# A scatter ring of four buffers instead of eight, and expert marks read for the last 8 tiles instead of the last 66

## The chip, the cores and the metric

One Trainium2 chip, and the program runs on one of its cores. The metric is the device time of one execution in microseconds (us). Three runs of the kernel before took 974.16, 974.37 and 975.75 us; the median is 974.37 us.

## The reference, cut to what matters

The model is one layer of a language model tower: a token embedding with graph features, a long convolution, and a mixture of experts (FFN). The change touches only the last one. In its core (B = 64 batches of S = 128 tokens, D = 192 channels, E = 8 experts, F = 768 hidden units, each token goes to its two best experts):

```
h  = tok(...)                                  # [64, 128, 192]
h  = h + conv(layernorm(h))
xf = layernorm(h).reshape(-1, 192)             # 8192 tokens
topk_vals, topk_idx = top_k(xf @ Wr.T, 2)
w  = softmax(topk_vals)
for each expert e:  y_e = gelu(xf @ Wi[e].T + bi[e]) @ Wo[e].T + bo[e]
out = h + sum over the token's two experts of  w_k * y_e
```

The kernel does not compute all experts for all tokens. It gathers, for each expert, the tokens that chose it, computes them, and adds the weighted result to the token's row of the output in DRAM. Each row of the output is thus added to twice, by two different experts.

## The kernel before, in words

The first half (some 500 us) makes h, the routing and the tables of row numbers. It writes h to `out`, the normalized rows to a DRAM table `xtab_d`, and each expert's weights, split in two bf16 parts, to `blob_d`.

The expert stage is a loop over NT = 72 tiles, q = 0 to 71. A tile is two blocks of 128 tokens of one expert (63 tiles) or one block (9 tiles, at the fixed places q = 3, 11, 20, 29, 38, 46, 54, 62 and 71; the list `TILES`). Which expert a tile belongs to is known only at run time. Tiles of one expert mostly stand side by side. Five engines work as a pipeline, each with its own instruction queue:

- GpSimd (POOL) issues the indirect DMAs. `fetch(q)` (line 582) gathers the input rows of tile q, one DMA for each block, into one of RX = 6 buffers. `add_rows(q)` (line 603) scatters the result rows of tile q to `out` with an add in the DMA, one DMA for each block. In turn q of its loop it issues `fetch(q + 5)` and then `add_rows(q - 2)`; so between the scatters of two neighbouring tiles stand the gathers of one later tile.
- ScalarE (ACT) splits the rows (`row_hi`, line 1018) and computes GELU from PSUM (lines 1030 and 1031).
- VectorE (DVE) computes the other half of the split, copies transposed rows, splits the hidden values (line 1440, counted by the semaphore `hid`), and in `bias_out(q)` adds the bias and scales the result by the routing weight into `yo[:, q % RY]` (lines 1450 and 1454). It then counts `yo_ready`.
- TensorE (PE) runs the up and down projections (lines 831 to 835, and 850 to 852) and transposes.
- SyncE (SP) reloads the weight buffers from `blob_d` where the expert changes (lines 502 and 505), two buffers, each in two DMAs.

Two orders matter for the change. First, two adds of the same output row must not be in flight together. A token appears at most once in one expert, so tiles of one expert never meet on a row; tiles of different experts can. `add_rows(q)` therefore always waits until the scatters of tile q - 2 have landed. Whether it also waits for those of tile q - 1 is decided by a number: VectorE compares the experts of neighbouring tiles (lines 1389 to 1395) and writes into `late` a semaphore value that is the one for q - 1 if the expert changed, and the one for q - 3, which is long reached, if not. POOL reads this number into a register with `value_load` in `landed_in_front` (line 589), twice for each tile, and waits for it (line 598; the profile shows the count that follows the wait, line 599). This is done from tile MARKED = 6 on. Tiles 1 to 5 always wait for the tile in front. The semaphores are `scat[h][q % 2]`, for block h.

Second, `yo` is a ring of RY = 8 results. `bias_out(q)` waits until the scatters of tile q - RY have landed before it writes.

Of the kernel before, what the change touches and what calls it, by code (L numbers as in the profile page):

```python
# [25 lines left out]
NT = FULLS + SINGLES  # L26
# [16 lines left out]
FIRST = 3  # L43
AHEAD = 5
RX = 6
RY = 8
TG = 16
TB = B // TG
PICKS = 2 * TB
# [6 lines left out]
C3 = TWO_PI - C1 - C2  # L56
MAGIC = 12582912.0
SPARE = 2 * TS
MARKED = 6
LATE = NT - MARKED  # L60


def tile_order():

    order, single = [], 0
    for full in range(FULLS + 1):
        for _ in range(SINGLE_AFTER.count(full)):
            order.append((2 * FULLS + single, 1))
            single += 1
        if full < FULLS:  # L70
            order.append((2 * full, 2))
    return order


TILES = tile_order()


def blocks(q):
    return range(TILES[q][1])


def block_of(q, h):
    return TILES[q][0] + h
# [6 lines left out]
def landed_by(h, q):  # L90

    return 16 * sum(TILES[k][1] > h for k in range(q, -1, -2))


assert len(TILES) == NT and 2 * FULLS + SINGLES == NC
assert MARKED % 2 == 0 and min(landed_by(h, MARKED - 3) for h in range(2)) > 0


def tower(nc, t, out):
# [3 lines left out]
    with ctx:  # L103
        def sb(name, shape, dt=fp32):
            return ctx.enter_context(nc.sbuf_tensor(name, shape, dt))

        def sem(name):
            return ctx.enter_context(nc.semaphore(name))
# [14 lines left out]
        def after(eng, semaphore, value):  # L123

            if not isinstance(value, int) or value > 0:
                eng.wait_ge(semaphore, value)
# [31 lines left out]

        cst = sb("cst", [128, 128 + 128 + 256 + 128 + 1 + NC + 2 * TG + 2 * LATE])
        held_from = cst[0:1, 641 + NC + 2 * TG:641 + NC + 2 * TG + 2 * LATE].rearrange("p (h k) -> p h k", h=2)  # L160
        powers = cst[:, 641 + NC:641 + NC + 2 * TG].rearrange("p (k g) -> p k g", k=2)
# [107 lines left out]
        eid = sb("eid", [1, NT], i32)  # L269
        marks = sb("marks", [1, 3, LATE])  # L270
        late = sb("late", [1, 2, LATE], i32)
        expert_row = sb("expert_row", [1, 2, NT])
# [15 lines left out]
        def carve_h(n):  # L288
            at_h[0] += n
            assert at_h[0] <= D * B  # L290
            return flat[:, at_h[0] - n:at_h[0]]
# [3 lines left out]
        hl = [carve_h(FC * TS // 2).bitcast(bf16).rearrange("p (f n) -> p f n", f=FC) for _ in range(W3)]  # L295
        yo = carve_h(RY * 2 * D).rearrange("p (a h d) -> p a h d", a=RY, h=2)
        xg_f = blob[:, 0:RX * XROW].rearrange("p (a h x) -> p a h x", a=RX, h=2)
# [85 lines left out]
        scat = [[sem(f"scat{h}{a}") for a in range(2)] for h in range(2)]  # L383
# [164 lines left out]
        @block.gpsimd  # L548
        def _(pool):
            def gathers(i):  # L550
                p = i % 2
                if i > 0:
                    pool.wait_ge(ev_in[1 - p][0], 16 * Q * ((i - 1) // 2 + 1))
                after(pool, emb_t, i - 1)
                for b in range(Q):
                    pool.indirect_dma_start(emb_g[:, p, b, :], None, t["word_emb"],  # L556
                                            bass.IndirectOffsetOnAxis(ap=ids_i[:, 0, i * Q + b:i * Q + b + 1], axis=0)).then_inc(emb_in[p], 16)
                after(pool, gvec, i - 1)
                for j in range(GRAPHS):
                    if j == 2:  # L560
                        pool.wait_ge(emb_in[p], 16 * Q * (i // 2 + 1))
                    elif i > 0:
                        pool.wait_ge(ev_in[1 - p][j + 1], 16 * Q * ((i - 1) // 2 + 1))
                    for b in range(Q):
                        pool.indirect_dma_start(ev_g[:, p, j, b, :], None, t["word_emb"],  # L565
                                                bass.IndirectOffsetOnAxis(ap=ids_i[:, 1 + j, i * Q + b:i * Q + b + 1], axis=0)).then_inc(ev_in[p][j], 16)

            pool.wait_ge(ids_in, 16)
            for i in range(NQ):
                gathers(i)  # L570


            for c in range(D0 // CC, NCH):
                k = c * CC - D0
                pool.wait_ge(conv_read, c + 1)
                nc.gpsimd.tensor_copy(rest_h[:, :, k:k + CC], Hs[:, :, c * CC:(c + 1) * CC]).then_inc(rest_done, 1)

            def fetch(q):
                after(pool, hid, q - RX + 1)
                for h in blocks(q):  # L580
                    c = block_of(q, h)
                    pool.indirect_dma_start(xg_f[:, q % RX, h, :], None, xtab_d,  # L582
                                            bass.IndirectOffsetOnAxis(ap=id_g[:, c:c + 1], axis=0)).then_inc(xg_in[q % RX], 16)

            def landed_in_front(h, q):

                if q < MARKED or TILES[q - 1][1] <= h:
                    return landed_by(h, q - 1)
                return pool.value_load(late[0:1, h, q - MARKED:q - MARKED + 1], min_val=landed_by(h, q - 3), max_val=landed_by(h, q - 1))  # L589

            def add_rows(q):

                before = [landed_in_front(h, q) for h in range(2)] if q > 0 else None
                for h in range(2):
                    if q > 1:
                        after(pool, scat[h][q % 2], landed_by(h, q - 2))
                    if q > 0:
                        after(pool, scat[h][(q - 1) % 2], before[h])
                        pool.sem_inc(pool_turn, 1)  # L599
                pool.wait_ge(yo_ready, q + 1)  # L600
                for h in blocks(q):
                    c = block_of(q, h)
                    pool.indirect_dma_start(out, bass.IndirectOffsetOnAxis(ap=id_s[:, c:c + 1], axis=0), yo[:, q % RY, h, :], None,  # L603
                                            compute_op=ALU.add).then_inc(scat[h][q % 2], 16)


            pool.wait_ge(xrow_out, 16 * NG)
            pool.wait_ge(w_out, 16 * E)
            pool.wait_ge(ids_done, 1)
            for q in range(FIRST):  # L610
                fetch(q)
            pool.wait_ge(h_out, 16 * (NG + 1))
            fetched = FIRST
            for q in range(NT):
                while fetched < min(NT, q + FIRST + 1 + min(q // 2, AHEAD - FIRST)):
                    fetch(fetched)
                    fetched += 1
                if q >= 2:
                    add_rows(q - 2)
            for q in range(NT - 2, NT):  # L620
                add_rows(q)
# [419 lines left out]
        def _(dve):  # L1041
# [125 lines left out]
            def split_lo(e):  # L1167
                dve.wait_ge(w_hi, e + 1)
                hi_up, lo_up, _, hi_down, lo_down, _ = parts(blob)
                v.tensor_tensor(lo_up, wst[:, 0:WI], hi_up, ALU.subtract)  # L1170
                v.tensor_tensor(lo_down, wst[:, WI:WE], hi_down, ALU.subtract).then_inc(w_lo, 1)
# [216 lines left out]
            raw = bank[1][0:1, :]  # L1388
            v.tensor_copy(marks[:, 0, :], raw[:, NT - LATE:NT])
            fence()  # L1390
            v.tensor_tensor(marks[:, 1, :], raw[:, NT - LATE - 1:NT - 1], marks[:, 0, :], ALU.not_equal)
            fence()
# [50 lines left out]
            def bias_out(q):  # L1443

                w, x, n = q % W3, q % RY, TILES[q][1]
                if q >= RY:
                    for h in blocks(q - RY):
                        dve.wait_ge(scat[h][q % 2], landed_by(h, q - RY))
                dve.wait_ge(down, q + 1)
# [79 lines left out]
```

## Time and profile before

| | |
|---|---|
| median of three runs | 974.37 us |
| time of the profiled execution | 975.75 us |
| its span (first to last instruction) | 973.5 us |
| PE busy | 847.8 us (87%) |
| DVE busy | 647.8 us (67%) |
| ACT busy | 526.6 us (54%) |
| POOL busy | 625.7 us (64%) |
| scatters, line 603 | 135, 222.9 us busy, mean 1651 ns |
| gathers of the stage, line 582 | 135, 142.4 us busy, mean 1055 ns |

The span is the time between the first and the last recorded instruction; the execution's own time is 2.25 us longer. Busy is the time in which an engine executed; between two DMA issues of POOL the profile shows 0.30 us in which it does not count as busy. The page's second part cuts the span into 40 slices of 24.3 us and gives each engine's busy share in tenths, 9 being 90% or more. The expert stage begins in the 21st slice.

### The profile page before, as it was taken

The numbers are of one execution on the slowest core, as the hardware profiler recorded it, in microseconds if no ns is written. First come the engines' busy times: TensorE is split into PE (matmuls) and PEld (weight loads), VectorE is DVE, ScalarE is ACT, GpSimd is POOL, SyncE is SP. The second block draws the span as 40 slices with busy tenths as digits, with TensorE's granted clock in tenths as the row PEclk, the third lists the DMA queues.
The fourth block names the chain that finished last, engine by engine and source line by source line (L and its number), as shares of the span: only waits on it lengthen the run. The fifth ranks groups of instructions, "written<-read, shape, count | busy, mean of one in ns | idle before, by whom it ended". The sixth has DMA issues, their size and how long they took to land. (4 is left out here: it accounts for less than half of the span.)

```text
span 973.5 us, 23050 instructions
## 1 busy us (share of the span) xinstructions
PE 847.8 (87%) x7352; PEld 804.5 (83%) x7352; DVE 647.8 (67%) x2149; ACT 526.6 (54%) x1284; POOL 625.7 (64%) x538
## 2 busy tenths in 40 slices
PE   3969899899997839995579999999999999999995
PEld 2859898898997738984359999999999999999994
DVE  3167866777678474987946666666666666667663
ACT  1222213312233134669847777777777778777773
POOL 6777777777777600100046687878878788787886
PEclk9957555665567658998579999999999999999998
DMA  7438557375574439981947465964866475333444
GB/s 243 137 81 261 184 156 238 120 237 185 155 258 135 137 87 265 245 261 33 229 160 209 79 155 109 252 148 92 226 158 152 88 189 112 56 59 59 63 58 46
DMA packets 100749, 148.82 MB, mean 153 GB/s; under 512 B 13459, under 2 KB 80454, under 8 KB 98614
## 3 DMA queue, kind: packets, MB, share of 16 engines
q1 hardware_dynamic: 61446, 85.48, 28.4%
q0 software_dynamic: 38208, 51.88, 27.0%
q10 hardware_dynamic: 1008, 10.34, 2.9%
q8 instruction: 49, 0.80, 0.3%
q14 instruction: 38, 0.31, 0.1%
HBM read 109.33 MB, written 38.33 MB: 152 GB/s over the span
## 5 line engine op out<-in xcount | busy, mean ns | idle before, releaser
L1030 ACT ACTIVATE Hs<-bank,U 128x256 bf16<-128x256 f32 (+1 forms) x432 | 211.0, 488 | 115.7 <-PE bank L835 115.7
L603 POOL DMA_INDIRECT out<-Hs,id_s x135 | 222.9, 1651 | 63.2 <-issue 47.6
L565 POOL DMA_INDIRECT ev_g<-in_word_emb,ids_i x192 | 189.6, 987 | 58.5 <-issue 57.0
L582 POOL DMA_INDIRECT blob<-xtab_d,id_g x135 | 142.4, 1055 | 123.4 <-DVEq L1416 82.2
L1440 DVE TENSOR_TENSOR Hs<-Hs 128x512 bf16<-128x512 f32 (+1 forms) x216 | 142.3, 659 | 112.1 <-ACT Hs L1031 111.0
L1031 ACT ACTIVATE Hs<-bank,U 128x256 f32<-128x256 f32 (+1 forms) x432 | 213.5, 494 | 0.0
L850 PE MATMUL bank<-U,Hs 128*128 128x192 bf16 x810 | 199.8, 247 | 0.0
L852 PE MATMUL bank<-U,Hs 128*128 128x192 bf16 x810 | 198.7, 245 | 0.0
L851 PE MATMUL bank<-U,Hs 128*128 128x192 bf16 x810 | 198.4, 245 | 0.0
L831 PE MATMUL bank<-wst,U 128*128 128x256 bf16 (+1 forms) x432 | 115.4, 267 | 4.2 <-DVE wst L1427 4.2
L832 PE MATMUL bank<-wst,U 128*128 128x256 bf16 (+1 forms) x432 | 115.3, 267 | 0.0
L834 PE MATMUL bank<-wst,U 128*128 128x256 bf16 (+1 forms) x432 | 115.3, 267 | 0.0
L833 PE MATMUL bank<-wst,U 128*128 128x256 bf16 (+1 forms) x432 | 115.3, 267 | 0.0
L835 PE MATMUL bank<-wst,U 128*128 128x256 bf16 (+1 forms) x432 | 115.3, 267 | 0.0
L672 PE MATMUL bank<-cs,ev_g 128*128 128x1 f32 x384 | 91.4, 307 | 5.8 <-DMA ev_g<-in_word_emb,ids_i 5.8
L673 PE MATMUL bank<-cs,ev_g 128*128 128x1 f32 x384 | 92.4, 310 | 0.0
L672 PEld LDWEIGHTS bank<-cs,ev_g 128*128 128x128 f32 x384 | 84.2, 271 | 6.1 <-DMA ev_g<-in_word_emb,ids_i 6.1
L673 PEld LDWEIGHTS bank<-cs,ev_g 128*128 128x128 f32 x384 | 85.6, 275 | 0.0
L556 POOL DMA_INDIRECT emb_g<-in_word_emb,ids_i x64 | 65.7, 1027 | 22.0 <-issue 19.2
L851 PEld LDWEIGHTS bank<-U,Hs 128*128 128x128 bf16 x810 | 79.4, 98 | 0.0
L850 PEld LDWEIGHTS bank<-U,Hs 128*128 128x128 bf16 x810 | 78.7, 97 | 0.0
L852 PEld LDWEIGHTS bank<-U,Hs 128*128 128x128 bf16 x810 | 78.5, 97 | 0.0
(230 smaller groups left out, 1642.8 us busy)
## 6 DMA issues: line engine op xcount, KB each, us to landing
U<-blob_d SPq DMA_DIRECT2D x22, 771.0 KB
U<-blob_d SPq DMA_DIRECT2D x22, 672.0 KB
adj_s<-in_adj SPq DMA_DIRECT2D x48, 256.0 KB, 8.2
ev_g<-kpad_d SPq DMA_DIRECT2D x24, 512.0 KB, 5.8
wst<-in_wsrc SPq DMA_DIRECT2D x8, 1344.0 KB
blob_d<-blob ACTq DMA_DIRECT2D x7, 1443.0 KB, 5.5
xtab_d<-U SPq DMA_DIRECT2D x4, 1552.0 KB, 16.2
out<-Hs SPq DMA_DIRECT2D x4, 1536.0 KB, 12.8
```

What stands on the lines that cost most here:

```text
L565: pool.indirect_dma_start(ev_g[:, p, j, b, :], None, t["word_emb"], bass.IndirectOffsetOnAxis(ap=ids_i[:, 1 + j, i * Q + b:i * Q + b + 1], ...
L582: pool.indirect_dma_start(xg_f[:, q % RX, h, :], None, xtab_d, bass.IndirectOffsetOnAxis(ap=id_g[:, c:c + 1], axis=0)).then_inc(xg_in[q % ...
L603: pool.indirect_dma_start(out, bass.IndirectOffsetOnAxis(ap=id_s[:, c:c + 1], axis=0), yo[:, q % RY, h, :], None, compute_op=ALU.add).then ...
L672: mm(bank[3][:, k:k + 1], ev_g[:, p, j, b, 0:D0], cs[:, p, k:k + 1], start=True, stop=True)
L673: last = mm(bank[3][:, 16 + k:17 + k], ev_g[:, p, j, b, D - 128:D], cs[:, p, k:k + 1], start=True, stop=True)
L831: mm(ps, hi[:, a], x0, start=True, stop=False)
L850: mm(ps, hh[w][:, f, n], hi[:, c], start=f == 0, stop=False)
L851: mm(ps, hh[w][:, f, n], lo[:, c], start=False, stop=False)
L852: last = mm(ps, hl[w][:, f, n], hi[:, c], start=False, stop=f == FC - 1)
L1030: f(hh[w][:, d, 0:width(q)], ps, ACT.Gelu, bias=bi[:, d:d + 1])
L1031: last = f(hf[w][:, d, 0:width(q)], ps, ACT.Gelu, bias=bi[:, d:d + 1])
L1440: last = v.tensor_tensor(hl[w][:, c:c + 2, 0:width(q)], hf[w][:, c:c + 2, 0:width(q)], hh[w][:, c:c + 2, 0:width(q)], ALU.subtract)
```

## The change

`RY` becomes 4. The marks are kept for the last `LATE = 8` tiles only (q = 64 to 71); `MARKED` is gone. `add_rows(q)` for every q below 64 waits for the landing of tile q - 1, whatever its expert. The registers for the last 8 tiles, 2 x 8 of them, are read in one go, after the gathers of the first three tiles are issued and before the loop. The host's constant array and VectorE's four operations for the marks shrink with LATE.

```
-RY = 8
+RY = 4
...
-MARKED = 6
-LATE = NT - MARKED
+LATE = 8
...
-            def landed_in_front(h, q):
-
-                if q < MARKED or TILES[q - 1][1] <= h:
-                    return landed_by(h, q - 1)
-                return pool.value_load(late[0:1, h, q - MARKED:q - MARKED + 1], min_val=landed_by(h, q - 3), max_val=landed_by(h, q - 1))
-
             def add_rows(q):
 
-                before = [landed_in_front(h, q) for h in range(2)] if q > 0 else None
                 for h in range(2):
                     if q > 1:
                         after(pool, scat[h][q % 2], landed_by(h, q - 2))
                     if q > 0:
-                        after(pool, scat[h][(q - 1) % 2], before[h])
+                        after(pool, scat[h][(q - 1) % 2], held[h, q] if (h, q) in held else landed_by(h, q - 1))
                         pool.sem_inc(pool_turn, 1)
...
             for q in range(FIRST):
                 fetch(q)
+            held = {(h, NT - LATE + k): pool.value_load(late[0:1, h, k:k + 1], min_val=landed_by(h, NT - LATE + k - 3), max_val=landed_by(h, NT - LATE + k - 1))
+                    for h in range(2) for k in range(LATE)}
             pool.wait_ge(h_out, 16 * (NG + 1))
```

## Rows read from the trace of the kernel before

**Rows 1.** The page, parts 1 and 6: busy time, and the up loads' count.
```profile
PE 847.8 (87%) x7352; PEld 804.5 (83%) x7352; DVE 647.8 (67%) x2149; ACT 526.6 (54%) x1284; POOL 625.7 (64%) x538
...
U<-blob_d SPq DMA_DIRECT2D x22, 771.0 KB
```

**Rows 2.** Expert stage: us, busy of PE, PEld, DVE, ACT, POOL, clock, DMA share, GB/s.
```profile
560.00:810.00 250.00, 245.82 (x2740) 231.98 (x2738) 168.21 (x428) 185.30 (x512) 195.86 (x146) 1.00 0.66 157
810.00:940.00 130.00, 127.82 (x1422) 120.77 (x1420) 88.11 (x218) 96.84 (x266) 103.05 (x77) 1.00 0.42 65
```

**Rows 3.** POOL's timeline, tiles 58 and 59: start, length, what, idle before.
```profile
902.93 1.62 POOL L603 DMA_INDIRECT out<-Hs,id_s  x1 [0.30 <-issue]
904.85 1.59 POOL L603 DMA_INDIRECT out<-Hs,id_s  x1 [0.30 <-issue]
906.75 1.02 POOL L582 DMA_INDIRECT blob<-xtab_d,id_g  x1 [0.30 <-DMA out<-Hs,id_s]
908.07 0.98 POOL L582 DMA_INDIRECT blob<-xtab_d,id_g  x1 [0.30 <-issue]
909.35 1.62 POOL L603 DMA_INDIRECT out<-Hs,id_s  x1 [0.30 <-issue]
```

**Rows 4.** VectorE's timeline: tile 58's result is ready, tile 62's begins.
```profile
885.88 0.70 DVE L1454 TENSOR_SCALAR Hs<-Hs,wk 128x192 f32<-128x192 f32 x2
...
910.30 0.35 DVE L1450 TENSOR_TENSOR Hs<-bank,U 128x192 f32<-128x192 f32 x1
```

**Rows 5.** The end: POOL's last scatter.
```profile
966.38 1.55 POOL L603 DMA_INDIRECT out<-Hs,id_s  x1 [0.31 <-issue]
```

**Rows 6.** The chain that ended last: a scatter from its issue's start to landing.
```profile
947.13 3.66 DMA out<-Hs,id_s
...
960.80 3.38 DMA out<-Hs,id_s
```

**Rows 7.** Line 599 behind tile 27: the count ends with its wait; ns, start.
```profile
L599 POOLq EVENT_SEMAPHORE  x1: 2080/2080/2080, 705.8 to 705.8; - x1
```

**Rows 8.** Tiles 27 and 28, a wait that the marks ask for: POOL's timeline.
```profile
701.03 1.60 POOL L603 DMA_INDIRECT out<-Hs,id_s  x1 [0.30 <-issue]
...
708.63 1.62 POOL L603 DMA_INDIRECT out<-Hs,id_s  x1 [2.91 <-DVE Hs L1454]
```

**Rows 9.** Tiles 12 and 13, one gather between them: POOL's timeline.
```profile
604.15 1.58 POOL L603 DMA_INDIRECT out<-Hs,id_s  x1 [0.30 <-issue]
...
607.35 1.66 POOL L603 DMA_INDIRECT out<-Hs,id_s  x1 [0.30 <-issue]
```

**Rows 10.** SP's timeline: weight loads at 675 us, and the last one.
```profile
675.14 6.93 SPq L502 DMA_DIRECT2D U<-blob_d  x2
...
809.66 0.34 SPq L505 DMA_DIRECT2D U<-blob_d  x1
```

**Rows 11.** Tiles 8, 9 and 25: POOL's timeline.
```profile
577.91 1.59 POOL L603 DMA_INDIRECT out<-Hs,id_s  x1 [0.30 <-issue]
...
582.49 1.62 POOL L603 DMA_INDIRECT out<-Hs,id_s  x1 [0.30 <-issue]
...
685.57 1.78 POOL L603 DMA_INDIRECT out<-Hs,id_s  x1 [0.30 <-issue]
```

**Rows 12.** Line 599 when tiles 8 and 24 had landed.
```profile
L599 POOLq EVENT_SEMAPHORE  x1: 42/42/42, 584.7 to 584.7; - x1
...
L599 POOLq EVENT_SEMAPHORE  x1: 43/43/43, 686.8 to 686.8; - x1
```

**Rows 13.** POOL's groups, 560 to 810 us: busy, mean, idle before them.
```profile
L603 POOL DMA_INDIRECT out<-Hs,id_s x73 | 120.1, 1645 | 32.2 <-issue 26.3 <-DVE Hs L1454 5.0 <-DMA out<-Hs,id_s 0.9
```

**Rows 14.** Two reads of marks, from the chain that ended last.
```profile
953.99 0.28 POOLq L589
...
954.53 0.28 POOLq L589
```

**Rows 15.** POOL's timeline: the first scatter of all.
```profile
518.85 1.81 POOL L603 DMA_INDIRECT out<-Hs,id_s  x1 [3.67 <-DVE Hs L1454]
```

More of the change, by code:

```diff
@@ L95 @@
 assert len(TILES) == NT and 2 * FULLS + SINGLES == NC
-assert MARKED % 2 == 0 and min(landed_by(h, MARKED - 3) for h in range(2)) > 0
+assert all(TILES[q][1] == 2 for q in range(NT - LATE - 1, NT - 1))
 def tower(nc, t, out):
```

## The prediction

> **What bounds the kernel now.** I read the page first. PE is busy 87% of the span and looks like the bound, and its granted clock is 1.00 (the upper level, 2.4 GHz) through the expert stage [rows 1, 2]. The stage by itself tells more: from 560 to 940 us PE is busy 98% of the time, POOL 78 to 79% [rows 2]. But POOL's timeline shows what that 79% hides. In a quiet stretch a tile is scatter 1.62, scatter 1.59, gather 1.02, gather 0.98 and four times 0.30 us between issues: from 902.93 to 909.35, 6.42 us, with nothing in it but the unavoidable 0.30 [rows 3]. So POOL issues without a pause, at the same pace as PE, and it is late: tile 58's result was ready at 885.88 + 0.70 = 886.6 [rows 4], and its scatter started at 902.93 [rows 3], 16.3 us or two and a half tiles later. In the last tiles, where no gathers are left, POOL needs only two scatters a tile and catches up, but it still ends last: its last scatter starts at 966.38 [rows 5], and the chain that ended last consists of scatters and their landings [rows 6]. I conclude that until tile 63 both engines are at their limit, and that any microsecond that POOL loses there comes out at the end, because it has no pause to make it up in. The kernel after will tell whether that is so.
>
> **When the new wait costs something.** Tiles 6 to 63 are 58 tiles that will now all wait for the tile in front. I read line 599 tile by tile: 17 of them waited already (tile 11 the first, tile 63 the last), so 41 waits are new: 26 before 810 us and 15 after. What one costs follows from two numbers.
>
> The first is how long a scatter takes to land: 3.66 and 3.38 us from the start of its issue [rows 6], thus about 1.9 us after the issue's end (3.5 less 1.6). The second is how long after the landing the next scatter can start. Tile 27's last landing released the count at 705.8 + 2.08, thus at 707.8 or 707.9 [rows 7], and tile 28's scatter began at 708.63 [rows 8]: 0.8 us. Together a waiting tile starts at the earliest 2.7 us after the end of the scatter in front. But two gathers stand in between, and they already take 0.30 + 1.02 + 0.30 + 0.98 + 0.30 = 2.9 us [rows 3]. Where the DMA queues are quiet the wait is over before POOL gets to it. It costs nothing, by a margin of 0.2 us. That is the cover, and it fails in two cases.
>
> Case one, a single gather in between, where the later tile is a single one. Of the new waits these are tiles 13, 22 and 31. Tile 12's last scatter ended at 605.73 and tile 13's first began at 607.35, 1.6 us later [rows 9]; it will be 2.7, so 1.1 us for each, **3.3 us** in all if nothing else delays the landing.
>
> Case two, a landing delayed by the weight loads. SP loads the up half of an expert 22 times, 771 KB each, and the down half as often [rows 1]; the loads come in clusters (two queued from 675.14 on), and the last is issued at 809.66 [rows 10]; the DMA rate is 157 GB/s before 810 us and 65 after [rows 2]. In the loaded stretch landings come late. Tile 8's last scatter ended at 579.50 and had landed only at 584.7 [rows 11, 12], while tile 9's started at 582.49; with the wait it cannot start before 584.7 + 0.8, 3.0 us later. Tile 24 landed at 686.8 [rows 12] and tile 25 had started at 685.57 [rows 11]: 2.0 us. The price of the 23 new waits of this stretch that are not in case one is bounded so. From below nothing: if a load's end decides when everything behind it lands, POOL loses the time once, and the next wait that it has anyway is shorter by as much; a shift of 3 us would be taken back at the next of the 12 old waits. From above I take what those old waits cost in the same stretch: the 73 scatters there had 32.2 us idle in front of them [rows 13], of which 73 x 0.30 = 21.9 is the normal gap, which leaves 10.3 us for 12 tiles, 0.86 each, and 23 x 0.86 = 19.8 us. I take 14.7 us, three quarters of it, 0.64 each: near the upper end, because that row is of the very same wait, and a little under it, because a POOL that has waited has no older scatters in the queue behind which the next would land late. After 810 us the 15 new waits cost 0.
>
> **The edits with no price.** The 16 register reads before the loop: two reads are 954.53 - 953.99 = 0.54 us apart [rows 14], so 8.6 us for POOL's queue, which runs ahead of its engine while the six first gathers are issued. If none of it were covered the first scatter would come up to 3.4 us late; if all of it, 0. I take 0, since POOL was idle for 3.67 us in front of its first scatter [rows 15]. The reads that go from the loop stood beside POOL's issues and give nothing, save some tenths at the tail, where one pair stands in the chain [rows 14]. VectorE's four mark operations get shorter under a wait for PE. The ring of four: `bias_out(q)` now waits for tile q - 4. Tile 62's began at 910.30 [rows 4], and tile 58's last scatter, issued at 904.85 [rows 3], landed about 3.5 us later, at 908.4. So even now the shorter ring would just not be felt. As soon as POOL falls back 2 us further it will be: VectorE then stands in front of `bias_out`, behind it the copies that PE needs for its next tile, and PE is slowed to POOL's pace. This costs nothing more as long as POOL is the slower one, since three results always lie ready for it.
>
> The Trainium skill, in "DMA: Bandwidth & Descriptors", section "Anatomy of one DMA — SWDGE (gpsimd) path", has a fixed cost of about 2.0 us for each DMA issued by GpSimd, most of it the receipt of the write, and adds the bytes at 436 GB/s; for a scatter of 98,304 bytes that is an estimate of 2.2 us. Counted from the issue's end, this would bring the next start to 3.0 us, over the 2.9 of the gathers, and each of the 38 new waits behind two gathers would cost 0.1 us, some 4 us more than my sum. This case's rows give about 1.9 us from the issue's end [rows 6], and I keep to them.
>
> **Sum.** 3.3 + 14.7 = 18.0 us, all of it on POOL's chain. The profiled execution took 975.75 us, so 993.75; it lies 1.38 us above the median of the runs, and against the median this is **992.4 us**.
>
> **The rivals.** (1) The delays are absorbed. The landings stay where the loads put them, old waits give the new ones back, and only case one and the tail remain: 0 to 3 us, 974 to 977 us. For it: 12 old waits lie among the new. Against: with the ring of four, PE and with it the loads move along with POOL, so they don't stand still.
> (2) The ring of four makes PE the bound. VectorE's late `bias_out` also delays the reload of the down weights, which waits for it, and at each of the 10 changes of expert PE waits some 3 us for a load (two queued loads occupied SP's queue for 6.93 us [rows 10]). 10 x 3 us beyond the forecast would be 1022 us; half of it, 1007. For it: the loads' slack is unknown once PE is held. Against: POOL has three tiles in hand.
> (3) Faster. The two scatters of a tile take 1.62 and 1.59 us [rows 3] and the last one, with no read beside it, 1.55 [rows 5]. If reading the marks is what costs these 0.07 + 0.04 us, POOL wins them on each of 58 tiles, 6 us, and this decides as soon as the new waits cost less than 6 us in all: with case one only, 974.4 + 3.3 - 6.4 = 971 us. Against: the gap between issues is 0.30 with reads and without.
> (4) That nothing changes because all tiles waited already is excluded: tile 9 was issued before tile 8 had landed [rows 11, 12].
>
> **How the numbers follow.** Forecast 0.70 (its own range 980 to 1004), rival one 0.13, rival two 0.12, rival three 0.05. The range 977 to 1006 leaves out most of rival one and three and the upper half of rival two, some 2 in 10. A difference under 0.2%, 1.9 us, cannot be told from none here. Slower by more than that: the forecast, rival two and a part of rival one, 0.86. The same: most of rival one, 0.10. Faster: 0.04.
>
> **What the changed profile would show.** Right: in front of POOL's first scatters before 810 us the idle time is well over 0.30 in some 20 of the new tiles, and after the last load it is 0.30; line 1450 waits for scatters; PE's busy share in the stage falls from 98% to about 94% with its clock at 1.00; tiles 13, 22 and 31 start no sooner than 2.7 us after the scatter in front. Wrong: a POOL that never idles but ends no later (rival one or three), idle time in the quiet stretch too (then the 0.2 us of margin were not there), or POOL waiting for line 1454 with PE waiting for loads (rival two). A granted clock below 1.00 in the stage would break the sum at any size of the waits.

## The result and the profile after

The changed kernel takes 1001.71 us (median of 4 runs, 999.98 to 1002.37), the kernel before beside it 975.06 us. The two medians lie 26.7 us apart. The ratio is 1.0287, with an interval of 1.0251 to 1.0323: slower by some 28 us, as the spans of the two profiled executions say too (1001.5 - 973.5). All 21 recorded executions of the changed kernel lie at 999.58 to 1009.65 us, with a median of 1004.26. Here and below a ratio rests on every execution outside the chip's slower state (one of e3, at 1013.60 us, is left out by that), so it need not be the quotient of the medians. I had forecast 992.4 us, slower by 18, with a range of 977 to 1006. The direction and the place were as forecast; the size of one term was not, and one step held by a narrow margin only.

The head of the page after:

```profile
span 1001.5 us, 22727 instructions
PE 853.1 (85%) x7352; PEld 805.2 (80%) x7352; DVE 643.3 (64%) x2149; ACT 526.7 (53%) x1284; POOL 623.6 (62%) x538
```

The two stretches of the expert stage by windows, cut where tile 44's first scatter starts (839.90; before, it is 812.56). The columns are those of [rows 2], and the last line is the first stretch of the kernel before, cut at the same tile:

```profile
560.00:840.00 280.00, 258.25 (x2821) 240.78 (x2819) 169.88 (x436) 190.95 (x527) 198.54 (x148) 0.99 0.60 143
840.00:968.00 128.00, 124.96 (x1382) 116.46 (x1380) 84.86 (x214) 93.92 (x258) 99.70 (x75) 1.00 0.39 59
```

```profile
560.00:812.50 252.50, 248.32 (x2769) 234.38 (x2767) 169.39 (x430) 187.80 (x519) 197.81 (x147) 1.00 0.67 157
```

Of the 28.0 us of longer span 27.3 have come up by the end of the first stretch (839.90 - 812.56). There PE's busy share fell from 98% to 258.25 / 280 = 92%; in the second it is still 98%. POOL does the same work in both kernels, 198.5 us after and 197.8 before, so what was added is idle time. The groups of the changed kernel show where (busy, mean, idle in front), for the two stretches:

```profile
L595 POOL DMA_INDIRECT out<-Hs,id_s x74 | 126.1, 1704 | 59.2 <-issue 42.0 <-DMA out<-Hs,id_s 14.2 <-DVE Hs L1448 3.0
...
L595 POOL DMA_INDIRECT out<-Hs,id_s x38 | 62.3, 1639 | 17.3 <-issue 16.1 <-DVE Hs L1448 1.2
```

Line 595 is the scatter, line 603 before. In the loaded stretch 59.2 us stand idle in front of 74 scatters. The normal gap of 0.30 takes 22.2 of them, which leaves 37.0, where the kernel before had 10.3 [rows 13]. The 74th is tile 44's first, with 0.30 in front of it. The difference, 26.7 us, is nearly the whole loss. In the quiet stretch the same working gives 17.3 - 11.4 = 5.9 us, where the kernel before had 15.1 - 11.1 = 4.0 in front of its 37 scatters from 810 to 938 us.

Single tiles show the mechanism. First tiles 8 and 9, in the changed kernel's POOL timeline:

```profile
578.34 1.59 POOL L595 DMA_INDIRECT out<-Hs,id_s  x1 [0.30 <-issue]
...
586.42 2.08 POOL L595 DMA_INDIRECT out<-Hs,id_s  x1 [3.84 <-issue]
```

And the instruction in POOL's sequencer that holds the wait (line 591 is line 599 before; the wait is in its length, in ns):

```profile
L591 POOLq EVENT_SEMAPHORE  x1: 4719/4719/4719, 580.9 to 580.9; - x1
```

Tile 8's last scatter ended at 579.93, landed at 580.9 + 4.7 = 585.6, and tile 9's began 0.8 us later. The idle time says "issue" because the profile finds no engine that released it; the wait for the landing stands in the sequencer. Before, tile 9's scatter had started at 582.49 [rows 11]. The waits that were there before gave something back. Tile 28 in the changed kernel:

```profile
726.68 1.02 POOL L581 DMA_INDIRECT blob<-xtab_d,id_g  x1 [0.30 <-issue]
728.00 0.98 POOL L581 DMA_INDIRECT blob<-xtab_d,id_g  x1 [0.30 <-DMA out<-Hs,id_s]
729.28 1.63 POOL L595 DMA_INDIRECT out<-Hs,id_s  x1 [0.30 <-issue]
```

It starts right behind its two gathers, with 0.30 idle where it had 2.91 [rows 8]. POOL came later, and tile 27's last scatter landed 1.9 us behind its issue's end this time, where before it had taken 5.2. And a quiet tile, 57 to 58, is a copy of [rows 3], 929.74 - 923.31 = 6.43 us, although it now waits:

```profile
923.31 1.62 POOL L595 DMA_INDIRECT out<-Hs,id_s  x1 [0.30 <-issue]
...
928.45 0.98 POOL L581 DMA_INDIRECT blob<-xtab_d,id_g  x1 [0.30 <-issue]
929.74 1.62 POOL L595 DMA_INDIRECT out<-Hs,id_s  x1 [0.31 <-issue]
```

I read both timelines tile by tile, as the gap from the end of one tile's last scatter to the start of the next tile's first, and took the differences. The last scatter starts 994.38 - 966.38 = 28.0 us later:

| part | us |
|---|---|
| tiles 13, 22 and 31, one gather in front | +3.8 |
| the other 23 new waits up to tile 43 | +27.0 |
| the 12 old waits up to tile 43 | -7.5 |
| the 15 new waits from tile 44 on | +1.9 |
| the scatters' own length (225.5 against 222.9 us busy) | +2.6 |
| first scatter later (519.53 against 518.85) | +0.7 |
| the rest (waits of tiles 1 to 5, old ones from 44 on, the tail) | -0.5 |

### The profile page after: what moved, and what is told of

It is laid out like the page before. It is cut to its first block and busy times, and to the rows that moved or that the text cites. A ratio compares the mean times of both kernels' runs of the same rounds, so it can differ in the third digit from the quotient of the medians.

```text
span 1001.5 us, 22727 instructions
## 1 busy us (share of the span) xinstructions
PE 853.1 (85%) x7352; PEld 805.2 (80%) x7352; DVE 643.3 (64%) x2149; ACT 526.7 (53%) x1284; POOL 623.6 (62%) x538
## 5 line engine op out<-in xcount | busy, mean ns | idle before, releaser
L595 POOL DMA_INDIRECT out<-Hs,id_s x135 | 225.5, 1670 | 88.6 <-issue 64.2
L581 POOL DMA_INDIRECT blob<-xtab_d,id_g x135 | 138.3, 1025 | 128.1 <-DVEq L1410 82.7
L1444 DVE TENSOR_TENSOR Hs<-bank,U 128x384 f32<-128x384 f32 (+1 forms) x72 | 38.3, 532 | 89.9 <-DMA out<-Hs,id_s 74.6
```

## The experiments

All are compared with the kernel before, run beside them on the same chip, at 976.3 to 976.6 us.

**The ring alone (e1).** `-RY = 8`, `+RY = 4` in the kernel before.

> The kernel before with RY = 4 and nothing else; the marks stay for all tiles from 6 on. Theory A (the added waits of POOL are the whole loss; the ring only couples VectorE to POOL): VectorE waits for scatters at line 1450 a few times, but POOL stays the engine that never pauses, so 975 us, within 1 us of the kernel before. Theory B (the ring is a part of the loss, because a VectorE that stands in bias_out also delays what POOL waits for): 977 to 980 us, with POOL's gathers or scatters waiting for VectorE more often than before.

Measured: 976.77 us, ratio 1.0004 (0.9993 to 1.0015). This is what theory A said. VectorE's waits for scatters hardly exist in its trace (total, times, longest):

```profile
DVE Hs L1450 <- DMA out<-Hs,id_s: 3.1, 6, 1.6
```

**The waits alone (e2).** `-RY = 4`, `+RY = 8` in the changed kernel.

> The changed kernel with RY = 8: the 41 new waits and the 16 reads ahead of the loop, but the old ring. Theory A: the same as the changed kernel, 1000 to 1003 us. Theory B: the ring's share comes back; the new waits after 810 us and the gaps with more than 0.82 us between landing and scatter cost some 4 us in the changed kernel, so 996 to 998 us. Theory C (a large ring lets PE and the weight loads run ahead on their own clock, so that late landings stay at fixed instants and the old waits give part back): 985 to 995 us.

Measured: 1006.15 us (999.80 to 1014.08), ratio 1.0318 (1.0278 to 1.0357). The loss is whole without the ring of four; theories B and C, by which it would be smaller with the old ring, are refuted. What I had not expected is a spread of 14 us, so I measured the changed kernel again, in five rounds.

**The changed kernel again (e5).**

> The changed kernel as it is, as the yardstick on this chip. By its first runs 1000 to 1002 us. It is here because e2 and e3, which have the ring of eight, spread over 997 to 1014 us. Theory D (the ring of four holds PE and its weight loads to POOL's pace and so fixes at which instant of a tile a load falls; it narrows the spread and costs nothing): the spread stays under 5 us. If the spread is a matter of the chip: 997 to 1014 us here too.

Measured: 1007.70 us (997.05 to 1011.14), ratio 1.0304 (1.0262 to 1.0345). Theory D falls: the spread comes with the waits, with either ring. The four runs behind the first median happened to lie close together; all 21 of the changed kernel there spread over 10 us already. But the ring does change how the stage runs. These are rows of the view of waits, of VectorE and PE in the changed kernel (total, times, longest), and then VectorE's in e2:

```profile
DVE Hs L1444 <- DMA out<-Hs,id_s: 74.6, 33, 6.5
...
PE bank L808 <- DVE wst L1417: 23.2, 18, 3.3
```

```profile
DVE wst L1416 <- ACT wst L1012: 19.3, 11, 4.4
...
DVE Hs L1444 <- DMA out<-Hs,id_s: 1.5, 5, 0.3
```

With four results in the ring VectorE stands in front of `bias_out` for 74.6 us in all. With eight it does not (1.5 us); there it stands in front of a row that ScalarE has not got yet, because POOL's gathers are late. Both are only the place where the rest of the kernel waits for POOL, and the time is the same.

**Only the loaded stretch, only the quiet stretch (e3, e4, e8).** In the kernel before:

```
-                if q < MARKED or TILES[q - 1][1] <= h:
+                if q < MARKED or 6 <= q < 44 or TILES[q - 1][1] <= h:      # e3; e8 is e3 with RY = 4
+                if q < MARKED or 44 <= q < 64 or TILES[q - 1][1] <= h:     # e4
```

> The kernel before (RY = 8, marks read in the loop), except that tiles 6 to 43, the stretch with weight loads, always wait for the tile in front: 26 new waits. If the loss is made by the loads' late landings: as much as e2, less at most 1 us. If every new wait costs the same (an issue path after a wait of 0.6 us or so): 26/41 of e2's loss, some 17 us, 992 us.

> The kernel before, except that tiles 44 to 63, where no weights are loaded, always wait for the tile in front: 15 new waits, each behind two gathers. If two gathers cover an undisturbed landing: 975 us, no more than 1 us above the kernel before. If every new wait costs the same: 15/41 of the loss, some 10 us, 985 us.

> e3 (waits for all of tiles 6 to 43, marks elsewhere) with RY = 4. Theory D: the spread of e3 (997 to 1014 us) closes up and the median comes down from 1011 to that of the changed kernel, 1000 to 1002 us. Without theory D: as e3, 1005 to 1012 us. If the ring adds a loss of its own beside the waits: above e3.

Measured: e3 1011.08 us, ratio 1.0314 (1.0265 to 1.0363); e8 1003.18 us (1000.02 to 1006.36), ratio 1.0267 (1.0240 to 1.0293); e4 977.79 us, ratio 1.0012 (0.9997 to 1.0027). The 26 waits among the loads make the whole loss, the 15 others none that can be told from nothing. The kernels of e3 and e8 still read their marks in the loop, so the 16 reads ahead of it have no part in the loss either. A price per wait is refuted. The kernels e2, e3, e5 and e8 have intervals that overlap; e8's narrower spread would fit theory D, but e5 speaks against it, so whether the ring has a share in the spread stays open.

**No weight loads (e6, e7).** In the kernel before (e6) and in the changed one (e7) the reloads go, so that both buffers keep their first weights; the results are computed with these.

```
-                with sp.If(e != held):
-                    load_up(e, w)
-                with sp.Else():
-                    sp.sem_inc(wi_in[w], 16)
+                sp.sem_inc(wi_in[w], 16)          # and the same for load_down and wo_in
```

> The kernel before without any reload of weights in the expert stage: both buffers keep the weights they start with, so the output is not the reference's; all else is as it was. It is the yardstick for e7. Every theory: a little faster than the kernel before, since the 12 old waits of the loaded stretch cost 10.3 us there and, undisturbed, only the ones behind one gather or none cost anything; 965 to 973 us.

> The changed kernel, also without any reload of weights. If the loss is made by landings that the loads delay: only the three tiles behind a single gather pay, 3.8 us in the changed kernel's trace, so 3 to 6 us above e6. If the waits cost something by themselves (the issue after a wait, the ring, the reads ahead of the loop): more than 10 us above e6.

Measured: e6 976.91 us, ratio 1.0010 (0.9994 to 1.0027); e7 975.22 us, ratio 0.9999 (0.9982 to 1.0016). Without loads the 41 new waits add nothing to the time. But two things came out other than expected. e6 is no faster than the kernel before, and e7's time lacks even the 3.8 us of the tiles behind one gather. The scatters of tile 64's first block and of the last tile tell why. Of e6 (line 595) and e7 (line 587):

```profile
931.37 1.58 POOL L595 DMA_INDIRECT out<-Hs,id_s  x1 [0.30 <-issue]
...
946.13 1.95 POOL L595 DMA_INDIRECT out<-Hs,id_s  x1 [2.78 <-DVE Hs L1446]
...
967.49 1.55 POOL L595 DMA_INDIRECT out<-Hs,id_s  x1 [0.30 <-issue]
```

```profile
936.83 1.58 POOL L587 DMA_INDIRECT out<-Hs,id_s  x1 [0.30 <-DVE Hs L1440]
...
965.02 1.55 POOL L587 DMA_INDIRECT out<-Hs,id_s  x1 [0.30 <-issue]
```

e7's POOL is 5.5 us behind e6's at tile 64 and ends no later. e6 takes 36.1 us from there to the last scatter and stands waiting for VectorE's results (2.78 us at 946.13); e7 takes 28.2. Where POOL never waits for results this way takes 26.5, as in the changed kernel:

```profile
967.87 1.58 POOL L595 DMA_INDIRECT out<-Hs,id_s  x1 [0.30 <-issue]
...
994.38 1.55 POOL L595 DMA_INDIRECT out<-Hs,id_s  x1 [0.31 <-issue]
```

So the last eight tiles hold a cushion of some 9 us. In the kernel before tile 64 starts at 939.47:

```profile
939.47 1.58 POOL L603 DMA_INDIRECT out<-Hs,id_s  x1 [0.30 <-issue]
```

That is 8.1 us behind e6, and 966.38 - 939.47 = 26.9: the loads had used up the cushion, to 0.4 us, before the change came.

**One half of the loads (e11, e12).** The changed kernel with the reloads of the up halves alone (e11) or of the down halves alone (e12); the edit is that of e7 for the other half.

> The changed kernel with the reloads of the up halves (771 KB each) and none of the down halves, so the output is not the reference's. Theory E (the loss is made by the down loads, which VectorE's bias_out releases right when POOL issues the next scatter): under 8 us above the kernel before. Theory F (any load that falls on a scatter delays it, in the measure of its bytes): half of the loss, 10 to 15 us, 986 to 991 us. Theory G (it needs up and down load queued together to delay a landing by more than the 2.9 us of the gathers): under 8 us here and in e12.

> The changed kernel with the reloads of the down halves (672 KB each) alone. Theory E: most of the loss, over 15 us. Theory F: half of it, 10 to 15 us. Theory G: under 8 us, and e11 as well. Some microseconds may be hidden in each of the two by the last tiles, where POOL catches up, as e7 showed: there POOL was 5.5 us later than in e6 at tile 64 and ended no later.

Measured: e11 981.96 us, ratio 1.0076 (1.0046 to 1.0106); e12 984.34 us, ratio 1.0085 (1.0059 to 1.0112). Theory E falls, as the down loads alone make neither most of it nor much more than the up loads. To judge F and G the cushion must be taken out, so I compare where tile 64 starts, in e11 and e12:

```profile
945.03 1.58 POOL L591 DMA_INDIRECT out<-Hs,id_s  x1 [0.30 <-issue]
```

```profile
948.47 1.58 POOL L591 DMA_INDIRECT out<-Hs,id_s  x1 [0.30 <-issue]
```

Behind e7 (936.83, no loads) this is 8.2 us for the up loads, 11.6 for the down loads, and 31.0 for both (967.87). By F it would be 15 or 16 each, by G close to nothing each. It lies between: each load alone delays landings, and both together by 11 us more than the sum. (By the times alone, 5.3 and 7.7 us above the kernel before, the condition set for G is met; the last tiles hide the rest.) These are single traces, and e11's ten times spread over 11 us, but the landings themselves agree: read from the wait behind each of tiles 6 to 43, the latest comes 4.2 us after the issue's end in e11 and 4.8 in e12, while in the changed kernel four come 5.4 to 5.7 us after it. What a pair does can be read at tiles 41 and 42 of the changed kernel, from SP's timeline, then POOL's, then the instruction that held the wait:

```profile
801.45 7.05 SPq L501 DMA_DIRECT2D U<-blob_d  x2
810.34 7.05 SPq L504 DMA_DIRECT2D U<-blob_d  x2
819.68 0.33 SPq L501 DMA_DIRECT2D U<-blob_d  x1
```

```profile
818.80 1.59 POOL L595 DMA_INDIRECT out<-Hs,id_s  x1 [0.30 <-issue]
...
826.58 1.62 POOL L595 DMA_INDIRECT out<-Hs,id_s  x1 [3.57 <-DMA out<-Hs,id_s]
```

```profile
L591 POOLq EVENT_SEMAPHORE  x1: 3047/3047/3047, 822.7 to 822.7; - x1
```

The lines for SP merge two loads each where they end in x2. The second down load is issued by 817.39 and an up load at 819.68; tile 41's last scatter, whose issue ends at 820.39, lands at 825.7, 5.4 us later instead of 2, and POOL is idle for 3.57 us.

**Without the cover (e9, e10).** In the kernel before (e9) and in e4 (e10) POOL gathers two tiles in every even turn from 44 on and none in the odd ones:

```
-                while fetched < min(NT, q + FIRST + 1 + min(q // 2, AHEAD - FIRST)):
+                while fetched < min(NT, q + FIRST + 1 + min(q // 2, AHEAD - FIRST) + (q >= 44 and q % 2 == 0)):
```

> The kernel before, except that from turn 44 on POOL gathers two tiles in every even turn and none in the odd ones: between the scatters of an even tile and the odd one behind it no gather stands. It is the yardstick for e10. Only tiles whose marks ask for it wait, four odd ones in the quiet stretch, which now have no cover: up to 4 x 2.4 = 10 us on POOL's chain; 976 to 986 us.

> e9 with the waits of e4 (tiles 44 to 63 always wait). Six new waits (tiles 49, 51, 53, 57, 59 and 61) now stand behind no gather. If an undisturbed wait lasts until 2.7 us after the scatter in front and gathers are what hid it in e4: 2.7 less the normal gap of 0.3 is 2.4 us each, 14 us above e9. If the wait is free for another reason: the same as e9.

Measured: e9 981.98 us, ratio 1.0056 (1.0030 to 1.0083); e10 998.49 us, ratio 1.0216 (1.0175 to 1.0257). The difference is 16.5 us, where 14 were expected. From tile 49 on all eight odd tiles of e10 have such a gap in front of their scatter, 2.70 to 2.90 us in six and 3.52 and 4.21 in two. Two of the eight, tiles 55 and 63, have it in e9 as well, because their marks ask for it; the other six are the new waits. The last four of the eight:

```profile
913.77 1.64 POOL L603 DMA_INDIRECT out<-Hs,id_s  x1 [2.76 <-DVE Hs L1454]
...
929.01 1.55 POOL L603 DMA_INDIRECT out<-Hs,id_s  x1 [2.80 <-DMA out<-Hs,id_s]
...
944.56 1.61 POOL L603 DMA_INDIRECT out<-Hs,id_s  x1 [2.70 <-DVE Hs L1454]
...
958.37 1.58 POOL L603 DMA_INDIRECT out<-Hs,id_s  x1 [2.90 <-issue]
```

The three names behind the arrow are one and the same wait. Where VectorE is named, its write happened to end shortly before: the single tile whose result it wrote at 918.66 is scattered at 953.85, so results lie ready for over 30 us. In e6's tail the name is right, for there the scatter follows its own result's write at the same 0.28 us each time (945.30 + 0.55, then 946.13).

The two longer gaps, of tiles 49 and 51, are not late landings. The wait for tile 50 and tile 51's scatter:

```profile
L599 POOLq EVENT_SEMAPHORE  x1: 2090/2090/2090, 865.9 to 865.9; - x1
...
869.89 1.78 POOL L603 DMA_INDIRECT out<-Hs,id_s  x1 [4.21 <-DVE Hs L1454]
```

The landing came at 868.0, 2.3 us behind the issue's end, and the scatter only 1.9 us after that instead of 0.8. The changed kernel, e4 and e7 show the same 1.9 us in front of tile 51, and all of them 1.5 in front of tile 49. It goes with the place in the program; its cause is open.

The same stretch that took the 15 waits for nothing in e4 pays as soon as the gathers stand elsewhere. With the usual 0.8 us an undisturbed wait ends 2.7 to 2.9 us behind the scatter in front, and two gathers, 2.9 us with the normal gaps, just hide it.

## Why the prediction came out as it did

- **What bounds the kernel.** Right for this change: POOL sets the end, and its idle time in the loaded stretch grew by 26.7 us, the time by 28. But "any microsecond that POOL loses there comes out at the end" was right by 0.4 us only. POOL does have a place to make time up in, the tail, and e6 and e7 show that it can hide some 9 us; the loads had used it up. A kernel without them would have been unchanged by the same edit.
- **The cover.** Right: 2.7 us against 2.9, shown by e4 from one side and by e10 from the other, but for tiles 49 and 51, whose slower start the 2.9 do not hide.
- **Case one.** 3.3 us forecast, 3.8 read (tile 13 had a landing that was late besides).
- **Case two, the step that was mis-sized.** "I take 14.7 us, three quarters of it, 0.64 each." The 23 waits cost 27.0 us, 1.17 each. That is above the end of 0.86 which I had taken for the upper one from the old waits' mean. The reason that I gave for going below it, that a POOL which has waited has nothing older in its queue, was not borne out: in the changed kernel landings after a wait are as late as without one (5.7 us behind tile 8 and 5.6 behind tile 24, where the kernel before had 5.2 and 4.2). Against it stand the 7.5 us that the old waits gave back. That was the mechanism of rival one, which I had as an alternative and not as a term; it works, but for a quarter of the cost. Net of it the term is 19.5 us, 0.85 per new wait, the upper end. The split differs between executions: the same working gives 1.20 to 1.29 us for each new wait in the traces of e3, e5 and e8, but 0.73 in that of e2 (999.80 us), where the old waits gave nothing back. Net of the old waits the five traces lie at 0.76 to 1.04.
- **The quiet stretch.** 0 forecast, 1.9 read in the tiles, nothing measurable by e4. Of the 1.9 us, 0.6 stand at tile 49 and 1.0 at tile 51, the two slow starts. Most landings there come 1.9 to 2.1 us behind the issue's end, against the 1.9 taken from [rows 6], and tiles behind two gathers like 58 start unchanged. The Trainium skill, in "DMA: Bandwidth & Descriptors", section "Anatomy of one DMA — SWDGE (gpsimd) path", led to an estimate of 2.2 us, which would have added 0.1 us to each tile. The trace does not agree: it has about 2.0 and adds nothing.
- **The reads ahead of the loop.** 0 taken. The first scatter came 0.7 us later in this trace, but that cannot be put down to the reads: in e3 and e10, which do not have them, it came 3.5 and 2.7 us later than in the kernel before. Of the 3.67 us of idle time in front of it [rows 15] 0.69 are left:

```profile
519.53 1.81 POOL L595 DMA_INDIRECT out<-Hs,id_s  x1 [0.69 <-DVE Hs L1448]
```

- **The ring.** Right: no price (e1), felt as soon as POOL falls back, and it then holds PE. Rival two, that it makes PE the bound, did not come: PE waits 23.2 us there, but e2 without that ring is no faster.
- **Rival three.** POOL won nothing from the reads that went: the first scatter of a tile still takes 1.62 us.
- **The signs.** PE's share fell to 94% over both stretches (383.2 of 408 us), its clock is 0.99 in the first and 1.00 in the second, and line 1444 (line 1450 before) waits for scatters, as foretold. Before 840 us idle time of more than 1 us shows in front of 15 of the new tiles, not 20: fewer, and longer. The sign that no new tile idles after the last load missed at tiles 49 and 51 (0.97 and 1.34 us).

## What to carry to other kernels

A wait for a DMA's landing is paid only as far as it outlasts what the waiting engine issues meanwhile, so price it as landing plus restart minus cover, and do that for the disturbed landings too: here 2.0 us is covered and 5.6 is not. Where an engine waits already, the mean price of its waits (0.86 us here) came near the net price of more of them (0.76 to 1.04 in five traces); it was no upper bound for each. Before saying that an engine has no slack, look at the tail, where its work per step is another, and measure how much of that slack is still unused.

## What the runs showed that I had not expected

- Loads on one queue and scatters on another add more than their parts: 8.2 and 11.6 us of lateness at tile 64 alone, 31.0 together. The Trainium skill, in "DMA: Bandwidth & Descriptors", section "Queues, rings and completion order", says that each DMA engine goes round robin between the queues that have work, a packet at a time. By that, two loads behind each other on SP's queue would lengthen the time in which a scatter shares the engines, not its share of them. The later landings with both halves (5.7 us against 4.2 and 4.8) do not speak against it, but no run here shows the packets' order, and the cause of the surplus stays open.
- The waits make the time uncertain. The kernel before stays within 973 to 982 us in all its runs, and without loads the changed kernel within 974 to 979; with waits and loads together it takes 997 to 1014, in one and the same comparison too (e5). What sets it in a run is left open; e2's trace shows only that the 23 waits can cost 16.8 us in one execution and 27 to 30 in others.
- The loads delay POOL by 8.1 us in the kernel before, and cost it nothing (e6).
